# Rounded rows and remainders of one batch laid under each other on chip, so that two groups of heads are stacked by one matmul each for keys and queries

## The chip, the cores and the metric

The kernel runs on the 8 cores of one Trainium2 chip. Every core has its own four of the 32 batches and the same weights; the cores exchange nothing. The time is device microseconds of the slowest core. Three runs of the kernel before took 82.58, 83.12 and 86.59 us, median 83.12.

A core has a matrix engine (TensorE: PE for its matmuls, PEld for its weight loads), VectorE (DVE), ScalarE (ACT), GpSimd (POOL) and SyncE (SP), which here issues all DMAs in one program order.

## The reference, cut to what matters

One transformer block, for 32 batches of 64 rows (channels) by 256 columns. First a cross attention with 8 heads of 8 channels: queries from the layer-normed `x`, keys and values from the context, a rotary embedding on queries and keys, a softmax over 256 positions. Then a mixture of 8 small experts of 176 hidden units, two of them chosen for a row.

```python
x = x + tanh(g_xattn) * attention(layernorm(x), ctx, Wq, bq, Wk, bk, Wv, bv, Wo, bo)
x = x + tanh(g_ffn)   * experts(layernorm(x), Wg, W1, W2, W3)

# attention, per batch and head (K_CH = 8)
q = rotary(split_heads(Wq @ x + bq)); k = rotary(split_heads(Wk @ c + bk)); v = split_heads(Wv @ c + bv)
p = softmax(q @ k.T / sqrt(8)); out = Wo @ join_heads(p @ v) + bo
```

## The kernel before, in words

A core's four batches are two pairs; the 128 rows of a pair are the 64 channels of its batch 0 above the 64 channels of its batch 1. Queries and keys after the rotary embedding are kept as two parts each: `kq_hi`, rounded to the matrix engine's 32-bit format, and `kq_lo`, the remainder. For pair 1 ScalarE rounds (`round_kq`, line 561) and GpSimd takes the remainder (`lo`, line 987).

The attention goes through eight groups, n = 0 to 7, of four heads. Group n belongs to pair n // 4, and g = n % 4 says which: g = 0 and 1 are batch 0, g = 2 and 3 batch 1. So groups 6 and 7 are the heads of batch 1 of pair 1.

A group begins with a stacking. `stack_k(n)` and `stack_q(n)` (lines 301 and 319) multiply a 0/1 selection matrix out of `sel_r` with the 128 rows of the pair, which spreads the group's channels over the partitions that the scores want: for each of its heads a block of 32 partitions with 24 rows, which are the rounded rows and remainders in three combinations. As rounded rows and remainders are two tensors on the same partitions, that takes two matmuls for keys (line 315) and two for queries (line 325), which are added up in PSUM. Half of the rows of each matrix, those of the other batch, are multiplied by zero.

ScalarE copies the result to `kqS` (`copy_kq`, line 569). SP then moves the group's four 24-row key blocks out of `kqS` into `kM`, each head in its own block with zeros around it: four DMAs of 24 KB (`mask_k`, line 241, the DMAs in line 249). `kM` has three buffers, so `mask_k(n)` waits until `score_t` of group n - 3 has run.

Then, per head: `score` (line 340) gives scores with queries down the partitions, VectorE takes each row's negated maximum (`row_max`, line 769), `add_max` (line 350) adds the maxima to the stacked queries, ScalarE copies them (`copy_qm`, line 586), `score_t` (line 364) gives the scores transposed with the maximum already off, ScalarE takes the exponential (`expo`, line 592), and `weigh` (line 378) multiplies with the values. After every second group VectorE divides by the softmax's sums (`normalise`, lines 778 to 789; the division is the product in line 785).

The groups overlap in an order written out by hand, separately for each engine. In iteration n of TensorE's loop (lines 486 to 502) stand, in this order, `score_t(n-1, 0)`, the stacking of group n + 2, `score(n, 2)`, `score_t(n-1, 1)`, `score(n, 3)`, `score_t(n-1, 2)`, `weigh(n-2)`, `add_max(n)`, `score(n+1, 0)`, `score_t(n-1, 3)`, `score(n+1, 1)`. So groups 6 and 7 are stacked in iterations 4 and 5. Two score banks alternate: `score` of a head waits for `row_max` of two heads before it.

SP's order is: the inputs, four pieces of the experts' up weights (`w_raw`), `mask_k(1)`, and then for n = 2 to 7 `mask_k(n)` followed by one more weight piece (`load_up` in line 239, later `load_down` in line 253). All of these stand in one queue, and a wait holds what is behind it.

GpSimd splits the weight pieces into rounded values and remainders meanwhile (lines 998 and 1002). The experts follow the attention, and TensorE does hardly anything but their matmuls from 48.5 us on.

Of the kernel before, what the change touches and what calls it, by code (L numbers as in the profile page):

```python
# [17 lines left out]
F32 = mybir.dt.float32  # L18
F32R = mybir.dt.float32r
# [3 lines left out]
ACT = mybir.ActivationFunctionType  # L23
# [3 lines left out]
B_ALL, C, T = 32, 64, 256  # L27
# [3 lines left out]
P = 128  # L31
PAIRS = B // 2
GH = 4
GPP = 2 * HEADS // GH
# [54 lines left out]
def build(nc, xc_in, w_proj, table, late, w_up, w_down, out):  # L89
    xc_d = xc_in.rearrange("(n b) c t -> n (b c) t", b=2)  # L90
    o_d = out.rearrange("(n b) c t -> n (b c) t", b=2)
    with ExitStack() as stack:
        def sb(name, shape, dt=F32):
            return stack.enter_context(nc.sbuf_tensor(name, shape, dt))
# [4 lines left out]
        def sem(name):  # L99
            return stack.enter_context(nc.semaphore(name))  # L100
# [8 lines left out]
        ident, iota8 = tab[:, A_ID:A_ID + P], tab_l[:, L_IOTA:L_IOTA + E]  # L109
        wo, gts, wv = tab_l[:, L_WO:L_WO + C + 1], tab_l[:, L_GATES:L_GATES + 2], tab_l[:, L_WV:L_WV + P]  # L110
        sel_r = sb("sel_r", [P, 4, GPP, P], F32R)
        ident_r, zeros_b = sb("ident_r", [P, P], F32R), sb("zeros_b", [P, 512], BF16)
        tg, tgo, tgh = sb("tg", [P, 2]), sb("tgo", [P, 1]), sb("tgh", [P, 1])
        powers, table_loaded = sb("powers", [P, 1]), sb("table_loaded", [P, 1])
# [9 lines left out]
        kq_hi, kq_lo = (sb(n, [P, PAIRS, 2, T], F32R) for n in ("kq_hi", "kq_lo"))  # L124

        vE = sb("vE", [P, PAIRS, TC, 2, 2 * GH, Q])
        kqS = sb("kqS", [P, 2, 2, T], F32R)
        kM = sb("kM", [P, KBUF, GH, T], F32R)
        qM = sb("qM", [P, 2, T], F32R)
# [40 lines left out]
        sel_ready, k_zeroed2 = sem("sel_ready"), sem("k_zeroed2")  # L170
# [5 lines left out]
        k_proj, q_proj, v_proj = sem("k_proj"), sem("q_proj"), sem("v_proj")  # L176
        rope = [sem("rope0"), sem("rope1")]
        k_hi0, k_rest, q_hi0 = sem("k_hi0"), sem("k_rest"), sem("q_hi0")
        hi_rounded, lo_split = sem("hi_rounded"), sem("lo_split")
        rope_copied, v_copied = sem("rope_copied"), sem("v_copied")  # L180
        k_stacked, q_stacked = sem("k_stacked"), sem("q_stacked")
# [17 lines left out]

        WARM_START, WARM_X, WARM_K, WARM_Q = 9, 1, 1, 1  # L200
        UP_EARLY, GATE = 4, 12
        ROPE_K, ROPE_Q, ROPE_1 = 3, 6, 6

        def q_stack(n):

            return stk[n % STK][:, 0:T]

        def k_stack(n):

            return (stk[n % STK] if n else st_bank[0])[:, T:2 * T]  # L210

        def kM_rows(j):

            return slice(Q * j, Q * j + MROW)

        def load_raw(i):

            return w_raw[:, i % RAW, 0:LOAD + (E if i < KD else 0)]

        def up_piece(t, i):  # L220
            return t[:, up_at(i):up_at(i + 1)]

        def dn_piece(t, i):
            return t[:].rearrange("p c t -> p (c t)")[:, i * LOAD:(i + 1) * LOAD]
# [3 lines left out]
        @block.sync  # L228
        def _(sp):
            sp.dma_start(xc[:, 0].rearrange("p i t -> p (i t)"), xc_d[0]).then_inc(x_in[0], 16)  # L230
            sp.dma_start(wp[:], w_proj).then_inc(wp_in, 16)
            sp.dma_start(tab[:], table).then_inc(tab_in, 16)
            sp.dma_start(xc[:, 1].rearrange("p i t -> p (i t)"), xc_d[1]).then_inc(x_in[1], 16)
            sp.dma_start(tab_l[:], late).then_inc(late_in, 16)

            def load_up(i):
                if i >= RAW:
                    sp.wait_ge(up_split, 1 + i - RAW)
                sp.dma_start(load_raw(i), up_piece(w_up, i)).then_inc(up_in[i], 16)

            def mask_k(n):

                sp.wait_ge(q_copied, n + 1)
                if n < KBUF:
                    sp.wait_ge(k_ones, GH * KBUF)
                if n >= KBUF:
                    sp.wait_ge(scored_t, 4 * (n - KBUF) + 4)
                for j in range(GH):
                    sp.dma_start(kM[kM_rows(j), n % KBUF, j, :].bitcast(F32), kqS[kM_rows(j), n % 2, 1, :].bitcast(F32)).then_inc(k_moved[n - 1][j], 16)

            def load_down(i):
                sp.wait_ge(up_split, 1 + UP_LOADS + i - RAW)
                sp.dma_start(load_raw(UP_LOADS + i), dn_piece(w_down, i)).then_inc(dn_in[i], 16)

            for i in range(UP_EARLY):
                load_up(i)
            mask_k(1)
            for n in range(2, GROUPS):
                mask_k(n)
                i = UP_EARLY + n - 2  # L260
                if i < UP_LOADS:
                    load_up(i)
                else:
                    load_down(i - UP_LOADS)
            for i in range(UP_EARLY + GROUPS - 2 - UP_LOADS, DN_LOADS):
                load_down(i)
            for p in range(PAIRS):
                sp.wait_ge(out_ready, p + 1)
                sp.dma_start(o_d[p], res[:, p, :]).then_inc(stored, 16)
            sp.wait_ge(stored, 16 * PAIRS)  # L270

        @block.tensor
        def _(pe):
# [27 lines left out]
            def stack_k(n):  # L301
                p, g = n // GPP, n % GPP
                if n == 0:
                    pe.wait_ge(sel_ready, 3)
                    pe.wait_ge(rope[0], 2)
                elif n == 2:
                    pe.wait_ge(rope_copied, 2)
                elif n == GPP:
                    pe.wait_ge(lo_split, 2)
                if n >= STK:  # L310
                    pe.wait_ge(qm_copied, n - STK + 1)
                for part, src in enumerate((kq_hi, kq_lo)):
                    if n == 0:
                        pe.wait_ge((k_hi0, k_rest)[part], 1)
                    mm = pe.matmul(k_stack(n), sel_r[:, 2 + part, g, :], src[:, p, 0, :],
                                   start=(part == 0), stop=(part == 1), skip_group_check=True)
                mm.then_inc(k_stacked, 1)

            def stack_q(n):

                p, g = n // GPP, n % GPP
                for part, src in enumerate((kq_hi, kq_lo)):
                    if n == 0:
                        pe.wait_ge((q_hi0, rope[0])[part], (1, ROPE_Q + 1)[part])
                    mm = pe.matmul(q_stack(n), sel_r[:, part, g, :], src[:, p, 1, :],
                                   start=(n == 0 and part == 0), stop=(part == 1), skip_group_check=True)
                mm.then_inc(q_stacked, 1)
# [225 lines left out]
        def _(act):  # L553
# [7 lines left out]
            def round_kq(i):  # L561
                act.wait_ge(rope[1], 3 * i + 3)
                nc.scalar.activation(kq_hi[:, 1, i, :], rot_a[:, 1, i, :], ACT.Identity).then_inc(hi_rounded, 1)
# [5 lines left out]
            def copy_kq(n):  # L569
                act.wait_ge(q_stacked, n + 1)  # L570
                if n >= 2:
                    act.wait_ge(scored, 4 * (n - 2) + 4)
                nc.scalar.activation(kqS[:, n % 2].rearrange("p a t -> p (a t)"), stk[n % STK][:],
                                     ACT.Identity).then_inc(q_copied, 1)
# [7 lines left out]
            def copy_qm(n):  # L582
                act.wait_ge(m_added, n + 1)
                if n >= 2:
                    act.wait_ge(scored_t, 4 * (n - 2) + 4)
                nc.scalar.activation(qM[:, n % 2, :], q_stack(n), ACT.Identity).then_inc(qm_copied, 1)  # L586

            def expo(n, h):
                act.wait_ge(scored_t, 4 * n + h + 1)
                if n >= 2:  # L590
                    act.wait_ge(pv_done, n - 1)
                nc.scalar.activation(probs[:, n % 2, h, :, :].rearrange("p s t -> p (s t)"), st_bank[h % 2][:],  # L592
                                     ACT.Exp, scale=SCALE).then_inc(exp_done, 1)
# [28 lines left out]
            def ones(buf, done, j):  # L622
                act.wait_ge(*done)
                rows = slice(Q * j, Q * j + Q)
                nc.scalar.activation(kM[rows, buf, j, :], kM[rows, buf, (j + 1) % GH, :].bitcast(F32),  # L625
                                     ACT.Identity, bias=1.0).then_inc(k_ones, 1)

            def select(r, kinds):
# [5 lines left out]
                                     ident.rearrange("p (j c) -> p j c", c=KCH).unsqueeze(1).to_broadcast([P, 2, P // KCH, KCH]),  # L634
                                     ACT.Identity).then_inc(sel_ready, 1)

            for j in range(GH):
                ones(0, (k_zeroed, 1), j)
            for j in range(GH):
# [28 lines left out]
            for n in range(1, GROUPS - 1):  # L668
                expo(n - 1, 0)
                expo(n - 1, 1)  # L670
                if n == 1:
                    round_kq(1)
                if n + 2 < GROUPS:
                    copy_kq(n + 2)
                expo(n - 1, 2)
                copy_qm(n)
                expo(n - 1, 3)


            last = GROUPS - 1  # L680
# [432 lines left out]
```

## Time and profile before

| | |
|---|---|
| median of three runs | 83.12 us (82.58 to 86.59) |
| the profiled execution | 82.17 us |
| span of its slowest core, core 1 | 80.4 us |
| spans of its other cores | 78.9 to 80.0 us |
| PE busy, PEld busy | 71.6 us (89%), 57.8 us (72%) |
| DVE busy, ACT busy, POOL busy | 57.7 us (72%), 44.3 us (55%), 45.6 us (57%) |
| granted clock of TensorE | 0.998 to 1.000 of full speed on all cores |
| row maxima (line 769), 32 of them | 20.8 us of DVE |
| exponentials (line 592), 32 of them | 18.6 us of ACT |
| DMA, all queues | 6.60 MB in 3751 packets |

A row of a timeline gives start and length in us from the first instruction of that core, engine, line, operation, output and inputs with their shapes, how many instructions are merged into it, and in brackets how long the engine sat idle before it and what released it. SPq is SyncE's queue: the time that it took to issue a DMA, not the transfer. The rest of the execution's 82.17 us lies around the span: 82.17 - 80.4 = 1.77 us.

### The profile page before, as it was taken

How to read it: one execution, taken by the hardware profiler on the slowest of the kernel's cores; microseconds unless marked ns; L12 is line 12 of the kernel's file. 1: busy time of each engine (PE TensorE's matmuls, PEld its weight loads, DVE VectorE, ACT ScalarE, POOL GpSimd, SP SyncE). 2: the span in 40 equal slices, each digit the busy share in tenths (PEclk: the TensorE clock that was granted, in tenths of full speed). 3: DMA queues.
4: the chain of work that ended last, by engine and by line, in shares of the span. 5: the costliest groups of instructions: out<-in, count | busy, mean ns of one | idle time of the engine just before them, and what ended most of it. 6: DMA issues, size and time to landing. Idle time of an engine off the chain costs nothing.

```text
span 80.4 us, 1647 instructions; the slowest of 8 cores (78.9 to 80.4 us)
## 1 busy us (share of the span) xinstructions
PE 71.6 (89%) x540; PEld 57.8 (72%) x540; DVE 57.7 (72%) x140; ACT 44.3 (55%) x96; POOL 45.6 (57%) x56
## 2 busy tenths in 40 slices
PE   4995997986999879999879999999989999999970
PEld 1353785965969476777646558876979999999960
DVE  4486787686858449785999764879997888297520
ACT  6986977488887847787753591722224322234200
POOL 7960538869999999999991334008599700000000
PEclk9999999999999999999999999999999999999999
DMA  0979991010616334353519700000000000001001
GB/s 6 285 125 251 269 330 63 25 36 26 190 47 155 81 63 149 51 190 48 180 33 255 273 1 12 0 0 0 0 0 0 8 0 0 0 0 65 0 0 65
DMA packets 3751, 6.60 MB, mean 82 GB/s; under 512 B 640, under 2 KB 1696, under 8 KB 3744
## 3 DMA queue, kind: packets, MB, share of 16 engines
q1 hardware_dynamic: 3744, 6.51, 29.8%
q8 instruction: 4, 0.07, 0.3%
q14 instruction: 3, 0.02, 0.2%
HBM read 5.55 MB, written 0.26 MB: 72 GB/s over the span
## 4 chain that ended last, share of the span: by engine, by line
PE 58%; DVE 17%; DMA 13%; issue 4%; SPq 2%; ACT 2%; DVEq 0%
DMA tab_l<-in_late_dram 8%; PE pv_bank L378 8%; PE s_bank L400 8%; PE s_bank L340 7%; PE st_bank L364 7%; PE stk_bank L400 6%; DVE mpl L769 5%; PE pv_bank L447 5%; DMA kM<-kqS 5%; PE aux L447 5%; PE st_bank L437 2%; DVE oT L785 2%; DVE h L859 2%; DVE oT L778 2%; PE stk_bank L350 2%
## 5 line engine op out<-in xcount | busy, mean ns | idle before, releaser
L769 DVE TENSOR_REDUCE mpl<-s_bank 128x2 fp32r<-128x512 f32 x32 | 20.8, 683 | 7.6 <-PE s_bank L340 7.3
L592 ACT ACTIVATE probs<-st_bank 128x512 f32<-128x512 f32 x32 | 18.6, 598 | 8.0 <-PE st_bank L364 7.3
L340 PE MATMUL s_bank<-kM,kqS 128*128 128x256 f32 x64 | 13.9, 302 | 1.9 <-DVE mpl L769 0.9
L1002 POOL TENSOR_TENSOR wup_lo<-w_raw,wup_hi 128x704 fp32r<-128x704 f32 (+1 forms) x8 | 13.6, 1700 | 0.7
L364 PE MATMUL st_bank<-qM,kM 128*128 128x256 f32 x64 | 13.4, 291 | 0.5 <-ACT qM L586 0.5
L340 PEld LDWEIGHTS s_bank<-kM,kqS 128*128 128x128 f32 x64 | 9.8, 189 | 3.2 <-issue 2.1
L364 PEld LDWEIGHTS st_bank<-qM,kM 128*128 128x128 f32 x64 | 9.9, 189 | 1.7 <-ACT qM L586 0.9
L378 PE MATMUL pv_bank<-probs,vE 128*32 128x256 f32 x128 | 8.6, 385 | 0.0
L1011 POOL TENSOR_TENSOR wdn_lo<-w_raw,wdn_hi 128x704 fp32r<-128x704 f32 x4 | 6.8, 1699 | 1.7 <-DVE oT L785 1.5
L617 ACT ACTIVATE hT_hi<-st_bank 128x512 fp32r<-128x512 f32 (+1 forms) x6 | 3.4, 563 | 7.0 <-PE st_bank L437 6.9
L998 POOL TENSOR_SCALAR wup_hi<-w_raw 128x704 fp32r<-128x704 f32 (+1 forms) x8 | 6.2, 779 | 0.1
L1007 POOL TENSOR_SCALAR wdn_hi<-w_raw 128x704 fp32r<-128x704 f32 x4 | 3.2, 790 | 5.4 <-DVE oT L785 5.3
L277 PE MATMUL s_bank<-zeros_b 128*128 128x512 bf16 x12 | 5.1, 565 | 1.2 <-DVE zeros_b L874 1.2
L378 PEld LDWEIGHTS pv_bank<-probs,vE 128*32 128x32 f32 x128 | 3.3, 109 | 2.5 <-ACT probs L592 0.2
L625 ACT ACTIVATE kM<-kM 32x256 fp32r<-32x256 f32 x12 | 5.0, 413 | 0.3
L610 ACT ACTIVATE rot_a<-s_bank 128x352 f32<-128x352 f32 x4 | 1.9, 462 | 5.5 <-PE s_bank L400 5.5
L867 DVE TENSOR_TENSOR hT_lo<-st_bank,hT_hi 128x512 fp32r<-128x512 f32 (+1 forms) x6 | 3.8, 639 | 1.2 <-ACT hT_hi L617 1.2
L400 PE MATMUL s_bank<-wup_hi,xT_hi 128*128 128x352 f32 (+1 forms) x16 | 4.2, 343 | 0.0
L400 PE MATMUL stk_bank<-wup_hi,xT_hi 128*128 128x352 f32 x16 | 4.2, 341 | 0.0
L962 POOL TENSOR_SCALAR veps<-mv 128x1 f32<-128x1 f32 x4 | 0.9, 224 | 5.6 <-DVE mv L801 3.5
L400 PE MATMUL s_bank<-wup_lo,xT_hi 128*128 128x352 f32 (+1 forms) x16 | 3.9, 324 | 0.0
L400 PE MATMUL s_bank<-wup_hi,xT_lo 128*128 128x352 f32 (+1 forms) x16 | 3.9, 324 | 0.0
(140 smaller groups left out, 167.2 us busy)
## 6 DMA issues: line engine op xcount, KB each, us to landing
w_raw<-in_w_up_dram SPq DMA_DIRECT2D x6, 352.0 KB, 4.1
w_raw<-in_w_down_dram SPq DMA_DIRECT2D x4, 352.0 KB, 4.2
w_raw<-in_w_up_dram SPq DMA_DIRECT2D x2, 356.0 KB, 7.8
kM<-kqS SPq DMA_DIRECT2D x28, 24.0 KB
xc<-in_xc_dram SPq DMA_DIRECT2D x2, 256.0 KB, 4.5
tab<-in_table_dram SPq DMA_DIRECT2D x1, 322.5 KB, 5.1
wp<-in_w_proj_dram SPq DMA_DIRECT2D x1, 256.0 KB, 3.4
out_dram<-res SPq DMA_DIRECT2D x2, 128.0 KB, 1.7
```

The source lines that it names most:

```text
L277: pe.matmul(to[:], zeros_b[:, 0:P], zeros_b[:], start=True, stop=True)
L340: mm = pe.matmul(s_bank[h % 2][:, t * T:(t + 1) * T], kqS[:, n % 2, 0, t * P:(t + 1) * P], kM[:, n % KBUF, h, :], start=True, stop=True)
L364: mm = pe.matmul(st_bank[h % 2][:, s * T:(s + 1) * T], kM[:, n % KBUF, h, s * P:(s + 1) * P], qM[:, n % 2, :], start=True, stop=True)
L378: mm = pe.matmul(pv_bank[Q * j:Q * j + Q, 0:T], vE[:, p, s, e, b * GH + j, :], probs[:, n % 2, j, s, :], start=(e == 0 and s == 0), stop=( ...
L400: mm = pe.matmul(to, a[i](k), b[j](k), start=(first and n == 0 and k == 0), stop=(last and n == 2 and k == KD - 1))
L447: mm = pe.matmul(y_bank[p][:, 0:T], a[:, j % HBUF, i * P:(i + 1) * P], w[:, b0 + i, :], start=(b0 + i == 0 and m == 0), stop=(b0 + i == FC ...
L592: nc.scalar.activation(probs[:, n % 2, h, :, :].rearrange("p s t -> p (s t)"), st_bank[h % 2][:], ACT.Exp, scale=SCALE).then_inc(exp_done, 1)
L625: nc.scalar.activation(kM[rows, buf, j, :], kM[rows, buf, (j + 1) % GH, :].bitcast(F32), ACT.Identity, bias=1.0).then_inc(k_ones, 1)
L769: nc.vector.tensor_reduce(mpl[:, n % 2, :, Q * h + MROW:Q * h + MROW + 1].rearrange("p t o -> p (t o)"), s_bank[h % 2][:].rearrange("p (t ...
L998: nc.gpsimd.tensor_scalar(up_piece(wup_hi, i), load_raw(i), 1.0, 0.0, ALU.mult, ALU.add).then_inc(up_rounded, 1)
L1002: nc.gpsimd.tensor_tensor(up_piece(wup_lo, i), load_raw(i), up_piece(wup_hi, i).bitcast(F32), ALU.subtract).then_inc(up_split, 1)
L1011: nc.gpsimd.tensor_tensor(dn_piece(wdn_lo, i), load_raw(UP_LOADS + i), dn_piece(wdn_hi, i).bitcast(F32), ALU.subtract).then_inc(dn_split, 1)
```

## The change: what it does

A new tensor `kq_b1` takes the 64 rows of batch 1 of pair 1 twice: its upper 64 partitions are a copy of these rows of `kq_hi`, its lower 64 partitions of these rows of `kq_lo`. Two DMAs from on-chip memory to on-chip memory, 64 rows of 2 KB each, make the copies. They stand in SP's order behind `mask_k(3)` and ahead of the weight piece that followed it, and wait for both remainders of pair 1 (`lo_split`).

A new selection matrix `sel_b` has the rows of `sel_r` for groups 6 and 7: the half for rounded rows on top, that for remainders below. ScalarE copies it in two instructions of 64 partitions by 512 columns (`select_b`), at the ends of iterations 1 and 2 of its loop.

Groups 6 and 7 are then stacked by one matmul for keys and one for queries. `stack_k(6)` and `stack_k(7)` wait for `sel_b` and for both DMAs.

```diff
+        MOVE_BEHIND = 3
...
+            def move_b1():
+
+                sp.wait_ge(lo_split, 2)
+                for part, src in enumerate((kq_hi, kq_lo)):
+                    sp.dma_start(kq_b1[part * C:(part + 1) * C].bitcast(F32).rearrange("p i t -> p (i t)"),
+                                 src[C:P, 1].bitcast(F32).rearrange("p i t -> p (i t)")).then_inc(b1_moved, 16)
...
             for n in range(2, GROUPS):
                 mask_k(n)
+                if n == MOVE_BEHIND:
+                    move_b1()
                 i = UP_EARLY + n - 2
...
             def stack_k(n):
...
+                if n >= GPP + 2:
+                    pe.wait_ge(sel_b_ready, 2)
+                    pe.wait_ge(b1_moved, 32)
+                    pe.matmul(k_stack(n), sel_b[:, 1, g % 2, :], kq_b1[:, 0, :], start=True, stop=True,
+                              skip_group_check=True).then_inc(k_stacked, 1)
+                    return
...
             def stack_q(n):
...
+                if n >= GPP + 2:
+                    pe.matmul(q_stack(n), sel_b[:, 0, g % 2, :], kq_b1[:, 1, :], start=False, stop=True,
+                              skip_group_check=True).then_inc(q_stacked, 1)
+                    return
...
+            def select_b(b):
+
+                act.wait_ge(sel_ready, 3)
+                rows = slice(b * C, (b + 1) * C)
+                nc.scalar.activation(sel_b[rows].rearrange("p a g c -> p a (g c)"),
+                                     sel_r[rows, b::2, 2 * b:2 * b + 2, :].bitcast(F32).rearrange("p a g c -> p a (g c)"),
+                                     ACT.Identity).then_inc(sel_b_ready, 1)
...
                 expo(n - 1, 3)
+                if n in (1, 2):
+                    select_b(n - 1)
```

## Rows read from the trace of the kernel before

**Rows 1.** Spans of three cores: span and mean granted clock of TensorE.
```profile
core 1: 80.4 us, clock 0.998
core 2: 80.0 us, clock 1.000
...
core 5: 79.6 us, clock 1.000
```

**Rows 2.** Chain of waits of core 1, iterations 3 and 4: start, length, what.
```profile
24.57 0.02 SPq L247
...
24.61 3.96 DMA kM<-kqS
...
30.80 0.14 issue
```

**Rows 3.** Timeline of TensorE's matmuls on core 1, iterations 3 and 4.
```profile
27.41 0.44 PE L350 MATMUL stk_bank<-ident_r,mpl 128*128 128x128 f32 x2
28.61 0.51 PE L340 MATMUL s_bank<-kM,kqS 128*128 128x256 f32 x2 [0.77 <-DMA kM<-kqS]
...
30.93 0.47 PE L340 MATMUL s_bank<-kM,kqS 128*128 128x256 f32 x2 [0.16 <-DVE mpl L769]
```

**Rows 4.** Timeline of SP's queue on core 1.
```profile
2.09 0.43 SPq L233 DMA_DIRECT2D xc<-in_xc_dram  x1
...
20.64 3.03 SPq L249 DMA_DIRECT2D kM<-kqS  x4
23.70 0.56 SPq L239 DMA_DIRECT2D w_raw<-in_w_up_dram  x1
24.61 3.38 SPq L249 DMA_DIRECT2D kM<-kqS  x4
```

**Rows 5.** DMA issues of core 1 between 23 and 25 us: KB, us to landing.
```profile
w_raw<-in_w_up_dram SPq DMA_DIRECT2D x1, 352.0 KB, 3.7
```

**Rows 6.** DMA issues of the whole span, from the page: KB, us to landing.
```profile
out_dram<-res SPq DMA_DIRECT2D x2, 128.0 KB, 1.7
```

**Rows 7.** Chain of waits of core 2, iteration 3.
```profile
25.49 3.33 DMA kM<-kqS
```

**Rows 8.** Timeline of GpSimd on core 1: remainders of pair 1.
```profile
18.92 1.42 POOL L989 TENSOR_TENSOR kq_lo<-rot_a,kq_hi 128x256 fp32r<-128x256 f32 x2
```

**Rows 9.** Timeline of TensorE's matmuls on core 1, iteration 5.
```profile
33.85 0.28 PE L315 MATMUL stk_bank<-kq_hi,sel_r 128*128 128x256 f32 x1
...
34.31 0.40 PE L340 MATMUL s_bank<-kM,kqS 128*128 128x256 f32 x2
...
34.79 0.45 PE L340 MATMUL s_bank<-kM,kqS 128*128 128x256 f32 x2
```

**Rows 10.** Timeline of VectorE on core 1, iteration 5: second row maximum of group 5.
```profile
33.94 0.68 DVE L769 TENSOR_REDUCE mpl<-s_bank 128x2 fp32r<-128x512 f32 x1
```

**Rows 11.** Timeline of ScalarE on core 1, iterations 2 and 3.
```profile
22.20 0.60 ACT L592 ACTIVATE probs<-st_bank 128x512 f32<-128x512 f32 x1 [0.35 <-PE st_bank L364]
...
25.99 0.60 ACT L592 ACTIVATE probs<-st_bank 128x512 f32<-128x512 f32 x1 [0.33 <-PE st_bank L364]
```

**Rows 12.** Timeline of VectorE on core 1, iteration 6.
```profile
40.07 1.71 DVE L785 TENSOR_TENSOR oT<-oT,rden 128x128 f32<-128x128 f32 x1
```

**Rows 13.** Timeline of GpSimd on core 1, the same stretch.
```profile
39.94 1.69 POOL L1002 TENSOR_TENSOR wup_lo<-w_raw,wup_hi 128x704 fp32r<-128x704 f32 x1
```

**Rows 14.** Timeline of VectorE on core 3, iteration 6.
```profile
39.34 0.28 DVE L785 TENSOR_TENSOR oT<-oT,rden 128x128 f32<-128x128 f32 x1
...
40.62 1.29 DVE L769 TENSOR_REDUCE mpl<-s_bank 128x2 fp32r<-128x512 f32 x2 [0.52 <-PE s_bank L340]
```

**Rows 15.** Timeline of VectorE on core 2, iteration 6.
```profile
40.32 0.64 DVE L785 TENSOR_TENSOR oT<-oT,rden 128x128 f32<-128x128 f32 x1
```

**Rows 16.** Timeline of GpSimd on core 2, the same stretch.
```profile
40.90 1.70 POOL L1002 TENSOR_TENSOR wup_lo<-w_raw,wup_hi 128x704 fp32r<-128x704 f32 x1
```

**Rows 17.** Timeline of TensorE on core 1, iteration 6: the output projection of pair 0.
```profile
42.31 0.65 PE L386 MATMUL aux<-att,tab_l 128*64 128x256 f32 x4 [0.53 <-DVE att L789]
```

More of the change, by code:

```diff
@@ L111, in build @@
         sel_r = sb("sel_r", [P, 4, GPP, P], F32R)
+        sel_b = sb("sel_b", [P, 2, 2, P], F32R)
         ident_r, zeros_b = sb("ident_r", [P, P], F32R), sb("zeros_b", [P, 512], BF16)
@@ L126, in build @@
         vE = sb("vE", [P, PAIRS, TC, 2, 2 * GH, Q])
+        kq_b1 = sb("kq_b1", [P, 2, T], F32R)
         kqS = sb("kqS", [P, 2, 2, T], F32R)
@@ L178, in build @@
         k_hi0, k_rest, q_hi0 = sem("k_hi0"), sem("k_rest"), sem("q_hi0")
+        b1_moved, sel_b_ready = sem("b1_moved"), sem("sel_b_ready")
         hi_rounded, lo_split = sem("hi_rounded"), sem("lo_split")
```

## The prediction, made before the changed kernel was run

> **What bounds the kernel now.** I read the spans of the cores first, then the chain of waits of the slowest, then the timelines of the engines that the change touches.
>
> The spans differ by core: core 1 ends last, core 2 0.4 us earlier [rows 1]. The time is that of whichever core is last, so what happens to core 2 counts too.
>
> In the attention, from 16 to 46 us, the chain is mostly TensorE's matmuls, so four matmuls less could show. But it leaves TensorE at three places near the change. In iteration 3 it goes through SP: `score(4,0)` would follow `add_max(3)` (two matmuls from 27.41, 0.27 us until the next can start, so 27.7) and starts at 28.61, having waited 0.77 us for the first key block of group 4 [rows 3]. That DMA was issued at 24.61, the moment the `kM` buffer came free, and landed 3.96 us later [rows 2]. Core 2 shows the same with 3.33 us [rows 7]. Ahead of it in SP's queue stands a 352 KB weight piece, issued at 23.70 [rows 4], landed 3.7 us later, at 27.40 [rows 5]. SP itself is nearly full: four key blocks take 3.03 us and a weight piece 0.56; between 24.26 and 24.61 it has 0.35 us to spare [rows 4].
>
> In iterations 4 and 5 the chain touches VectorE's row maxima, and in iteration 6 a product of VectorE, line 785: 1.71 us on core 1 [rows 12] where core 3 has 0.28 [rows 14]. On core 1 a GpSimd product with two on-chip inputs ran from 39.94 to 41.63 [rows 13], and VectorE's ended at 41.78, 0.15 after it. So the later one waited for the other's whole instruction.
>
> **What is removed.** Four matmuls with their weight loads. On core 1 the four stacking matmuls of group 7 start at 33.85 and what follows them at 34.31 [rows 9]: 0.46 us, 0.115 each. Two less is 0.23 us for each group, 0.46 in all, and that is the most that TensorE can gain here.
>
> Little of it reaches the end. In iteration 4, `score(4,3)` started at 30.93 after 0.16 us of waiting for a row maximum [rows 3], and that maximum depends on `score(4,0)`, ahead of the stacking. 0.23 us less in between makes the wait 0.39. Gain 0. In iteration 5, `score(5,3)` at 34.79 [rows 9] needs the second row maximum of group 5, which ends at 33.94 + 0.68 = 34.62 [rows 10]. From a maximum's end to the matmul behind it pass about 0.13 (in iteration 4 the step from 30.80 [rows 2]), so it could start at 34.75 at best. Gain 0.04, which I leave out; the upper bound is 0.23, for a core where VectorE is not that close.
>
> **What is added on ScalarE.** Two copies of 64 x 512. No row has one; the exponential of 128 x 512 takes 0.60 [rows 11], and I take that (below it lies half, by the partitions; above, two of them). The first stands ahead of `expo(1,0)`, the second ahead of `expo(2,0)`. Behind each is an idle stretch of ScalarE, 0.35 and 0.33 us [rows 11]. So at most 0.60 - 0.35 = 0.25 and 0.60 - 0.33 = 0.27 pass on to `score_t`, which waits for the exponentials, together 0.52 at `score(4,0)`. That is less than the 0.77 us it waits anyway on core 1, and less than what the DMAs add below. Cost 0 while that wait stands; without it, up to 0.52.
>
> **What is added on SP.** First the wait: the remainders end at 18.92 + 1.42 = 20.34 [rows 8], over 3 us before SP gets there, so 0. Then two issues. No row shows a 64-row DMA inside the chip. The nearest is the 128-row load with the same 2 KB rows: 0.43 [rows 4]. The other end is a key block, on-chip too but of 24 rows: 3.03 / 4 = 0.76 with its gap [rows 4]. I take 0.43 + 0.04 gap, as row length and an even row count match; both ends stay in the range. The Trainium skill (DMA: Bandwidth & Descriptors, "Why a DMA increments its semaphore by 16 and not by 1") says that such a DMA uses the largest number of engines up to 16 that divides both sides' rows and that the issuing queue itself writes the rest of the count. By that rule 64 rows go like 128, and 24 rows (12 engines) are a costlier case, which speaks for 0.43.
>
> So the weight piece is issued at 23.70 + 2 x 0.47 = 24.64, 0.94 late, and `mask_k(4)` at 24.64 + 0.60 = 25.24, 0.63 late, as the 0.35 us to spare absorb the rest. Behind that wait `score(4,0)`, and `load_up(6)` and `mask_k(5)`; these two have slack (`mask_k(5)` waits for a matmul right behind `score(4,0)`), and the weight pieces are needed by GpSimd only microseconds later.
>
> How late the key block lands: by its own issue 0.63; if it lands behind the weight piece, 0.94. The rows are for the second: the block landed 3.96 and 3.33 us after issue [rows 2, 7], 1.17 us after the weight piece on core 1 [rows 5]. The Trainium skill (the same page, "Queues, rings and completion order") says that each DMA engine consumes its descriptors in ring order; by it the block stays behind the weight piece and the delay is 0.94, without it 0.63. I take 0.94 at `score(4,0)`; with issues of 0.79 each the weight piece is 1.58 late, the upper end. The moves themselves land long before 29.7, when `stack_k(6)` needs them: TensorE's new waits cost 0.
>
> **Where that goes.** GpSimd's chain of weight splits does not move. So each core's VectorE comes 0.94 late to line 785 and meets another phase of GpSimd. Core 2: line 785 at 40.32 + 0.94 = 41.26 [rows 15] falls into the GpSimd product of 40.90 to 42.60 [rows 16] and ends at 42.75, 1.49 us instead of 0.64. On core 3 the next row maximum still had 0.52 us to spare after 0.28 [rows 14], so 0.80 is free: 0.69 more. Core 2 ends at 80.0 + 0.94 + 0.69 = 81.6, for any delay between 0.6 and 1.6, as GpSimd sets it. Core 1: at 41.01 it still falls into the product that blocks it now and ends at 41.78 as before; TensorE's 0.53 us of waiting [rows 17] shrinks, and core 1 loses 0 to 0.5. Another core at 79.6 [rows 1] with one worst collision (1.69 + 0.15 - 0.80 = 1.04) ends at 81.6 as well.
>
> Sum: span 81.6 against 80.4, +1.2; 82.17 + 1.2 = 83.4 for the profiled execution. That execution is 0.95 under the median of the three runs; put on the median it would be 84.3. **I say 83.6**, nearer the first, because an execution like the median's probably has a collision already (an estimate).
>
> **Rivals.** (A) The forecast: key blocks of group 4 late, +0.5 to +1.6, 82.7 to 83.8. (B) Hidden: the block's landing is held by something that does not move with SP, or the last core's collision goes away as much as the delay adds. For it: core 1's block landed 1.17 us after the weight piece, later than a place right behind it explains, and core 1 is partly absorbed. Against: core 2 has no such cushion. 0 to +0.5, so 82.2 to 82.7. (C) Slower than 2%: the moves fill the DMA engines longer than they take to issue. Place: the same rings, ahead of the weight piece. Price: a 128 KB store takes 1.7 us to land [rows 6]; two in a row, 3.4, would push the weight piece and the block behind it by up to 3.4 - 0.94 = 2.5 us; with 2.3 core 2's line 785 comes after GpSimd's product, it ends at 80.0 + 2.3 = 82.3, time 84.1. It decides once the two transfers outlast 2.1 us. Against: the stores' 1.7 is mostly latency, which overlaps. (D) TensorE's saving shows and the block is not late: 82.17 - 0.46 = 81.7.
>
> **Chances.** A 0.62, B 0.18, C 0.16, D 0.04. About 2% (1.7 us) is what a measurement of this kernel can tell from no change. Faster by more needs more than D gives: 0.03. Slower by more is C and a tail of A, on cores whose collisions add up: 0.20. Within: 0.77. The range: from B's lower half, 82.3, to the upper end of the issue price put on the median, 83.12 + 1.8 (79.6 + 1.58 + 1.04 = 82.2, 1.8 over 80.4), 84.9.
>
> **What would show it.** SP: two moves of about 0.43 us between `mask_k(3)` and the weight piece, `mask_k(4)` some 0.6 us later against `score_t(1,3)`. TensorE: the wait before `score(4,0)` longer than 0.77 on core 1 and present on all cores; the waits before `score(4,3)` near 0.4; no wait at `stack_k(6)`. VectorE: line 785 of 1.5 us on another core than core 1. I am wrong if the key block of group 4 lands as before, if ScalarE's copies hold up iterations 2 and 3 by over 0.5 us, or if issues cost 0.7 or more.

## The result: 2.2% slower, and the profile after

The changed kernel takes 84.05 us (median of ten runs, 83.61 to 84.42). Ten runs of the kernel before have a median of 82.25 us. The ratio is 1.0221, with a 95% interval from 1.0186 to 1.0255, so it is slower by 1.5 to 2.1 us, and the 2% line lies inside the interval. The ratios here and below leave out executions that were slow as a whole or on one core, such as the 86.59 us of the kernel before and three of the eight of `e3_one_matmul_only`, the traced one among them. The profiled execution took 83.82 us with a span of 82.0.

The spans of three cores after (columns: core, span, mean granted clock of TensorE), which answer to [rows 1]:

```profile
core 1: 82.0 us, clock 1.000
...
core 4: 81.9 us, clock 1.000
...
core 7: 80.4 us, clock 1.000
```

All cores have become longer, by about 1 us (core 5) to 2.9 (core 4), 1.8 in the mean. The share line of the chain of waits, from the profile's page before and then after:

```profile
PE 58%; DVE 17%; DMA 13%; issue 4%; SPq 2%; ACT 2%; DVEq 0%
...
PE 50%; DVE 16%; DMA 12%; SPq 7%; issue 6%; ACT 5%; DVEq 0%; ACTq 0%
```

SPq, the time in which the chain runs through SyncE's issuing, has gone from 2% to 7%. Where that comes from is in SP's queue on core 1 (start, length in us; compare [rows 4]):

```profile
21.62 3.03 SPq L260 DMA_DIRECT2D kM<-kqS  x4
24.69 0.57 SPq L249 DMA_DIRECT2D kq_b<-kq_hi  x1
25.30 0.57 SPq L249 DMA_DIRECT2D kq_b<-kq_lo  x1
25.92 0.58 SPq L243 DMA_DIRECT2D w_raw<-in_w_up_dram  x1
26.60 3.12 SPq L260 DMA_DIRECT2D kM<-kqS  x4
```

The two moves take 0.57 us each, not 0.43. Against the first issue of `mask_k(3)`, the weight piece starts 25.92 - 21.62 = 4.30 us later, where it was 23.70 - 20.64 = 3.06 [rows 4], and `mask_k(4)` 4.98 us later, where it was 3.97. There is no room left in front of the weight piece, and the spare 0.35 us behind it has gone as well. `score(4,0)` follows. The chain of waits of core 1 has this DMA and, further on, the product of `normalise` (line 818, which was 785):

```profile
26.60 3.62 DMA kM<-kqS
...
33.78 1.46 DVE oT L818
```

TensorE on core 1 (in brackets the idle time before and what ended it; compare [rows 3] and [rows 9]):

```profile
27.74 0.47 PE L387 MATMUL st_bank<-qM,kM 128*128 128x256 f32 x2 [0.34 <-ACT probs L615]
...
29.14 0.44 PE L373 MATMUL stk_bank<-ident_r,mpl 128*128 128x128 f32 x2
30.26 0.50 PE L363 MATMUL s_bank<-kM,kqS 128*128 128x256 f32 x2 [0.69 <-DMA kM<-kqS]
...
31.32 0.28 PE L328 MATMUL stk_bank<-kq_b,sel_b 128*128 128x256 f32 x1
31.43 0.27 PE L342 MATMUL stk_bank<-kq_b,sel_b 128*128 128x256 f32 x1
...
32.58 0.47 PE L363 MATMUL s_bank<-kM,kqS 128*128 128x256 f32 x2 [0.22 <-DVE mpl L802]
```

The first row is new: a `score_t` waits for an exponential, as ScalarE's copies have made the exponentials late. `add_max(3)` itself therefore starts 29.14 - 21.62 = 7.52 us behind `mask_k(3)`, where it was 27.41 - 20.64 = 6.77. So TensorE comes 0.75 us late to the place where it waits for the key block, and still waits 0.69 us there, for the block is later still.

The stacking of group 6 is one matmul for keys and one for queries, waits for nothing, and the wait for the row maximum behind it has 0.22 us, more than the 0.16 of [rows 3]. From `score(4,0)` to `score(4,3)` it is 32.58 - 30.26 = 2.32 us, and in the kernel before 30.93 - 28.61 = 2.32 as well: the saved time is idle time.

Then the second part of the loss. VectorE and GpSimd on core 1, iteration 4 (the first row is VectorE's product, the second GpSimd's):

```profile
33.70 1.53 DVE L818 TENSOR_TENSOR oT<-oT,rden 128x128 f32<-128x128 f32 x1
...
33.37 1.72 POOL L1035 TENSOR_TENSOR wup_lo<-w_raw,wup_hi 128x704 fp32r<-128x704 f32 x1
```

And on core 0, iteration 6:

```profile
40.58 1.77 DVE L818 TENSOR_TENSOR oT<-oT,rden 128x128 f32<-128x128 f32 x1
...
40.50 1.70 POOL L1035 TENSOR_TENSOR wup_lo<-w_raw,wup_hi 128x704 fp32r<-128x704 f32 x1
```

A product that takes 0.28 us alone [rows 14] starts while GpSimd's runs and ends about 0.15 us after it (33.70 + 1.53 = 35.23 against 35.09; 42.35 against 42.20). In the kernel before only core 1 had such a full collision [rows 12, 13]; the other products there take 0.28 to 0.88 us. Now each core has one: cores 1, 4 and 6 in the first `normalise` (1.53, 1.55, 1.42 us), the other five in the second (1.53 to 1.77). The Trainium skill (SBUF — State Buffer, "SBUF: two separate sides") says that a VectorE operation with two on-chip inputs and a GpSimd operation that reads on-chip memory lock each other out for the whole instruction, whichever starts first. These rows agree with it.

The following table was worked out from the traces: for each kernel the mean over its eight cores, less that of the kernel before, of two stretches. The first is from the issue of `mask_k(3)` to `score(4,0)`, 7.40 us before. (`score(4,0)` counts from its weight load.) The second adds up two stretches that hold the two products: from `score(4,0)` to the start of the first `row_max` of group 5, and from `score(6,0)` to the start of the first `row_max` of group 7 (4.72 + 4.83 us before).

| kernel | time ratio (95%) | to `score(4,0)` | the two products' stretches |
|---|---|---|---|
| after | 1.0221 (1.0186 to 1.0255) | +0.92 | +0.61 |
| `e1_moves_only` | 1.0277 (1.0236 to 1.0318) | +1.35 | +0.49 |
| `e4_small_moves` | 1.0280 (1.0206 to 1.0354) | +1.38 | +0.62 |
| `e2_selects_only` | 1.0028 (0.9992 to 1.0065) | +0.35 | -0.10 |
| `e3_one_matmul_only` | 1.0037 (0.9990 to 1.0083) | -0.08 | -0.09 |
| `e5_load_first` | 1.0210 (1.0132 to 1.0287) | +0.70 | +0.30 |
| `e6_late_load` | 1.0110 (1.0028 to 1.0192) | +0.34 | -0.10 |
| `e7_before_late_load` | 1.0026 (0.9985 to 1.0066) | -0.39 | -0.10 |
| `e10_act_queue` | 1.0183 (1.0112 to 1.0254) | +0.66 | +0.74 |
| `e8_yield` | 1.0160 (1.0082 to 1.0239) | +0.99 | -0.06 |
| `e9_before_yield` | 0.9969 (0.9942 to 0.9996) | -0.09 | -0.10 |
| `e11_all_hidden` | 0.9930 (0.9892 to 0.9968) | -0.38 | -0.04 |
| `e12_before_early` | 0.9905 (0.9872 to 0.9939) | -0.39 | -0.10 |

For the change the two columns give 1.53 us. The rest of its 1.77 us in the mean span is 0.33 at the start, as `mask_k(3)` itself comes at 20.6 to 21.6 us, 20.5 to 21.5 before, and -0.09 elsewhere. No instruction of the change stands ahead of `mask_k(3)`, and in the traces of kernels without the moves its mean goes from 20.9 to 21.3 us anyway (21.2 in the change), so the 0.33 is not put down to the change. (-0.10 in the last column is core 1's collision of [rows 12] that is gone, spread over eight cores.)

The same traces give the time from the issue of group 4's first key block to its landing, mean of eight cores (lowest to highest): 3.34 us before (2.89 to 3.96) and 3.30 after (2.96 to 3.74). With no weight piece ahead of it, it is 1.95 to 1.97 in `e12_before_early` and `e7_before_late_load` (1.92 to 2.02), and 2.35 in `e6_late_load` and `e11_all_hidden` (2.26 to 2.44), where the two moves stand ahead of it.

### The profile page after: what moved, and what is told of

The parts are those of the page before. It is cut to its first block, busy times and chain, and to the rows that moved or that the text cites. A ratio compares the mean times of both kernels' runs of the same rounds, so it can differ in the third digit from the quotient of the medians.

```text
span 82.0 us, 1645 instructions; the slowest of 8 cores (80.4 to 82.0 us)
## 1 busy us (share of the span) xinstructions
PE 72.4 (88%) x536; PEld 57.6 (70%) x536; DVE 57.7 (70%) x140; ACT 45.4 (55%) x98; POOL 45.6 (56%) x56
## 3 DMA queue, kind: packets, MB, share of 16 engines
q1 hardware_dynamic: 3904, 6.77, 29.1%
## 4 chain that ended last, share of the span: by engine, by line
PE 50%; DVE 16%; DMA 12%; SPq 7%; issue 6%; ACT 5%; DVEq 0%; ACTq 0%
DMA tab<-in_table_dram 8%; PE s_bank L423 7%; PE s_bank L363 6%; PE pv_bank L401 6%; DVE mpl L802 6%; PE stk_bank L423 6%; PE st_bank L387 5%; PE pv_bank L470 5%; PE aux L470 5%; DMA kM<-kqS 4%; SPq L260 4%; PE st_bank L460 2%; DVE h L892 2%; DVE oT L818 2%; ACT kM L648 2%
## 5 line engine op out<-in xcount | busy, mean ns | idle before, releaser
L802 DVE TENSOR_REDUCE mpl<-s_bank 128x2 fp32r<-128x512 f32 x32 | 20.9, 683 | 7.9 <-PE s_bank L363 7.6
```

What stands on the lines that cost most here:

```text
L802: nc.vector.tensor_reduce(mpl[:, n % 2, :, Q * h + MROW:Q * h + MROW + 1].rearrange("p t o -> p (t o)"), s_bank[h % 2][:].rearrange("p (t ...
```

## The experiments

Each is timed against the kernel before on the same chip.

### One part at a time

**The moves alone.** `select_b` and the new branches of `stack_k` and `stack_q` are taken out; groups 6 and 7 are stacked as before.

```diff
 def stack_k(n):
-    if n >= GPP + 2:
-        pe.wait_ge(sel_b_ready, 2)
-        pe.wait_ge(b1_moved, 32)
...
-    if n in (1, 2):
-        select_b(n - 1)
```

> The two moves stand in SP's order as in the change; no selection copies on ScalarE, and groups 6 and 7 are stacked by two matmuls each as before. Theory (the moves make the weight piece and the key blocks of group 4 late, and VectorE's product then meets another phase of GpSimd): almost the whole loss, ratio 1.017 to 1.024, score(4,0) about 0.9 us later after mask_k(3) than before. Rival 1 (ScalarE's selection copies): no loss, ratio 1.000. Rival 2 (the waits and the form of the one-matmul stacking): no loss, 1.000.

Measured 1.0277, above the expected 1.024: the whole loss comes from two DMAs whose result nobody reads. It is even 0.5 us more than the full change, though the intervals overlap. On core 1 of this kernel the wait at `score(4,0)` is 1.49 us, on core 0 it is 2.18. On core 1 the clock falls after it (granted clock in the column behind POOL; the engines' columns are busy us and instructions):

```profile
29.00:30.00 1.00, 0.00 (x0) 0.00 (x0) 0.00 (x0) 0.38 (x1) 1.00 (x1) 1.00 0.19 59
30.00:31.00 1.00, 0.55 (x4) 0.55 (x4) 0.00 (x0) 0.00 (x0) 0.92 (x3) 0.89 0.09 25
31.00:32.00 1.00, 1.00 (x6) 1.00 (x6) 0.97 (x3) 0.55 (x1) 1.00 (x1) 0.50 0.61 67
...
34.00:35.00 1.00, 1.00 (x13) 0.69 (x16) 1.00 (x3) 0.99 (x3) 1.00 (x1) 0.90 0.09 25
```

TensorE did nothing in the stretch from 29 to 30 us, and from 31 to 34 us the clock granted is 0.50, the lower level of 1.2 GHz; two score matmuls there take 0.63 us, where they take 0.40 at full clock. In three of the four runs the core that ends last has a mean clock of 0.979 or 0.978; in the fourth such a core ends level with one at 1.000. Core 0, with the longer wait, shows no such stretch. So a wait for a DMA can bring a second cost, and on which core it comes isn't set by its length alone.

**The copies alone.** Only `select_b`, at its two places; no moves, stacking as before.

```diff
 expo(n - 1, 3)
+if n in (1, 2):
+    select_b(n - 1)
```

> Only the two selection copies on ScalarE, no moves, stacking as before. Theory: they are hidden in ScalarE's idle time and in the wait before score(4,0), ratio 0.998 to 1.004. Rival 1 (ScalarE): ratio 1.015 or more, with waits of score_t for the exponentials in iterations 2 and 3.

1.0028, which is not told from no change; but `score(4,0)` comes 0.35 us later in the mean, and waits for no DMA on any core. ScalarE on the core that ended last:

```profile
22.29 0.62 ACT L652 ACTIVATE sel_b<-sel_r 64x512 fp32r<-64x512 f32 x1
...
26.56 0.63 ACT L652 ACTIVATE sel_b<-sel_r 64x512 fp32r<-64x512 f32 x1
```

A copy of 64 partitions takes 0.62 us, no less than `copy_kq` with its 128 partitions by 512 columns (0.59 in the kernel before). The cost without cover comes out of the table: 7.75 us to `score(4,0)` here, 7.01 in `e12_before_early`, where neither copies nor a DMA wait stand there. That is 0.74 us, more than the bound of 0.52 in the prediction; 0.39 of it is hidden, for so much the key block costs the kernel before in the mean (7.40 - 7.01).

**The saving alone.** Groups 6 and 7 are stacked from rounded rows only, one matmul each, without moves and copies; the remainders of these groups are left out.

```diff
-for part, src in enumerate((kq_hi, kq_lo)):
+one = n >= GPP + 2
+for part, src in enumerate((kq_hi,) if one else (kq_hi, kq_lo)):
```

> Groups 6 and 7 are stacked by one matmul each for keys and queries out of the rounded rows alone; the remainders of these groups are left out. No moves, no copies. Theory: VectorE's row maxima hold iterations 4 and 5, so of the 0.46 us of matmuls next to nothing comes back, ratio 0.997 to 1.001. Rival (the saving reaches the end): 0.46 us of 82.2, ratio 0.994.

1.0037 (0.9990 to 1.0083). The 0.46 us of matmuls, 0.6%, don't reach the end: a gain of 0.1% at most is inside the interval.

### Issue time, or bytes?

**Small moves.** The moves alone, each of 64 rows of 512 bytes, a quarter of the bytes.

```diff
-sp.dma_start(kq_b1[part * C:(part + 1) * C]..., src[C:P, 1]...)
+sp.dma_start(kq_b1[part * C:(part + 1) * C, 0, 0:128].bitcast(F32),
+             src[C:P, 1, 0, 0:128].bitcast(F32)).then_inc(b1_moved, 16)
```

> As the moves alone, but each moves 64 rows of 512 B instead of 2 KB, a quarter of the bytes. If the time that SP takes to issue them is the cost, ratio 1.012 to 1.022 (issues of 0.43 to 0.57 us each as before). If the time that the transfers take on the DMA engines is the cost, most of the loss goes: ratio 1.000 to 1.008.

1.028, above both forecasts, and nothing gained on `e1_moves_only`. SP's queue on the core that ended last, and the DMA issues there (KB each, us to landing):

```profile
26.05 0.57 SPq L249 DMA_DIRECT2D kq_b<-kq_hi  x1
26.66 0.58 SPq L249 DMA_DIRECT2D kq_b<-kq_lo  x1
...
kq_b<-kq_hi SPq DMA_DIRECT2D x1, 32.0 KB, 1.9
```

The issue takes 0.57 us for 32 KB as for 128 KB. The landing is 1.9 us after it, and 2.3 with all the bytes in `e1_moves_only`. A quarter of the bytes lands 0.4 us sooner and wins nothing, so the bytes of the moves are not the cost; rival C's price, two transfers of 1.7 us in a row that fill the engines, isn't paid.

**The weight piece ahead of the moves.** Same DMAs, another order behind `mask_k(3)`.

```diff
 mask_k(n)
-if n == MOVE_BEHIND:
-    move_b1()
...
     load_down(i - UP_LOADS)
+if n == MOVE_BEHIND:
+    move_b1()
```

> The change with one swap in SP's order: the weight piece first, then the two moves, then mask_k(4). The piece is issued on time, the key blocks of group 4 some 0.9 us late. If the landing of the weight piece sets when the key block lands (it is behind it on the DMA engines), score(4,0) is 0 to 0.5 us late and the ratio 1.002 to 1.012. If the key block's own issue sets it, nothing is won: ratio 1.018 to 1.026.

A miss: 1.021, not 1.002 to 1.012. The weight piece goes out in time, but `mask_k(4)` is issued 4.95 us after `mask_k(3)` in the mean, as late as in the change (4.98), and the chain of the last core, core 3, has the same long landing:

```profile
26.20 3.67 DMA kM<-kqS
```

So it isn't the piece's lateness alone: the key block comes late by its own issue too. But the cores differ. On five of the eight `score(4,0)` no longer waits for the block, which lands 2.7 to 3.0 us after its issue, and what is left there is the copies' delay. The other three (landing after 3.5 to 3.7 us, waits of 0.54 to 0.68) have a collision in the first `normalise` and are the three that end last.

**The moves on ScalarE's queue.** SP's order is that of before; ScalarE issues both moves behind the second copy's place in iteration 2.

```diff
-                if n == MOVE_BEHIND:
-                    move_b1()
...
+                if n == 2:
+                    move_b1()    # act.wait_ge(lo_split, 2), act.dma_start(...)
```

> The change with the two moves issued by ScalarE, behind its selection copies of iteration 2, so that SP's order is that of before. Theory: the key blocks are no longer late, but ScalarE loses about 1.1 us more in iteration 3, of which its idle time of 0.3 us covers a part: ratio 1.004 to 1.014. If the moves cost what they cost by their transfers, whoever issues them: 1.018 or more.

Again worse than expected, 1.0183, and where the rival had put it; but the trace doesn't show the rival's mechanism. ScalarE's queue, TensorE's waits and the chain of waits on core 6, which ended last:

```profile
25.17 0.50 ACTq L655 DMA_DIRECT2D kq_b<-kq_hi  x1
25.70 0.61 ACTq L655 DMA_DIRECT2D kq_b<-kq_lo  x1
```

```profile
27.46 0.47 PE L378 MATMUL st_bank<-qM,kM 128*128 128x256 f32 x2 [0.62 <-ACT probs L606]
...
29.47 0.51 PE L354 MATMUL s_bank<-kM,kqS 128*128 128x256 f32 x2 [0.17 <-DMA kM<-kqS]
```

```profile
25.20 4.23 DMA kM<-kqS
```

`mask_k(4)` is issued 4.14 us after `mask_k(3)`, only 0.14 later than before and as in `e2_selects_only`. The moves do hold the key block up: it lands 3.45 us after its issue in the mean, 2.85 in `e2_selects_only`. But core 6 is the only one where TensorE waits for it, 0.17 us. What makes `score(4,0)` late on all eight cores is ScalarE: in iteration 3 TensorE waits 0.60 to 0.63 us for an exponential, 0.34 to 0.35 in `e2_selects_only`. So of the 0.66 us at `score(4,0)` 0.35 are the copies, and the other 0.31 come with the issuing on ScalarE. The collisions add 0.74: seven cores have a product of 1.65 to 1.76 us in the second `normalise`, core 6 one of 1.79 in the first. The expectation had left them out.

The Trainium skill (DMA: Bandwidth & Descriptors, "Issuing engines are not separate DMA queues") says that DMAs of all issuing engines run on the same 16 DMA engines and interleave, and that another issuer saves only the issuing time, "which is usually small relative to the DMA itself". The first half agrees with the later landing in this run. As to the second, a move's issue is 0.57 us of the 2.3 that it takes to land, and in this place that is not small: 1.2 us of issuing stood in a queue with 0.35 us to spare [rows 4].

**No weight piece ahead.** The change, but nothing except the moves stands between `mask_k(3)` and `mask_k(4)`; that weight piece and all later ones go one group later. `e7_before_late_load` is the kernel before with that order.

```diff
+MOVED_LOAD = 3
...
-i = UP_EARLY + n - 2
+if n == MOVED_LOAD:
+    continue
+i = UP_EARLY + n - 2 - (n > MOVED_LOAD)
```

> The change with the weight piece that stood behind the moves put off until behind mask_k(4), and each later piece by one group as well. SP then issues mask_k(4) only 0.3 us later than before, with no weight piece ahead of it. Theory: the key block lands about 2.1 us after its issue, near 27.1 on the clock of core 1's trace before, ahead of add_max(3)'s end, so score(4,0) waits for no DMA; ratio 0.996 to 1.004. If something else of the change costs the time (the one-matmul form, TensorE's waits), the ratio stays above 1.012.

> The kernel before with the same order of the weight pieces, as the counterpart. Theory: the waits of 0 to 0.77 us before score(4,0) go, ratio 0.993 to 0.999; then the change done in this order is worth the ratio of the two. If the weight piece did not hold the key block up, 1.000.

1.0110 and 1.0026, both above what was expected. In `e6_late_load` `mask_k(4)` is 0.35 us later than before (4.35 us behind `mask_k(3)`), and TensorE doesn't wait for it:

```profile
28.92 0.44 PE L376 MATMUL stk_bank<-ident_r,mpl 128*128 128x128 f32 x2
29.19 0.45 PE L366 MATMUL s_bank<-kM,kqS 128*128 128x256 f32 x2
```

The full collisions have gone with the delay (no product over 0.9 us). What stays is the copies' 0.34 and a new loss near the end, about 0.4 us in the mean, which the timeline of GpSimd on the last core names:

```profile
45.47 0.78 POOL L1043 TENSOR_SCALAR wdn_hi<-w_raw 128x704 fp32r<-128x704 f32 x1 [2.18 <-DMA w_raw<-in_w_down_dram]
46.32 0.23 POOL L998 TENSOR_SCALAR veps<-mv 128x1 f32<-128x1 f32 x1
46.63 0.57 POOL L1000 TENSOR_TENSOR rstd<-veps,powers 128x1 f32<-128x1 f32 x1
```

A late weight piece held GpSimd for 2.18 us, and the second layer norm's small operations stood queued behind it. `e7_before_late_load` has the same at 1.62 us and loses about 0.2 there, half of the 0.39 that it gains at `score(4,0)`; the order of the pieces wasn't free, as both expectations had taken it to be. Against each other the two kernels differ by 1.0110 / 1.0026 = 1.008, 0.7 us, and by 0.34 + 0.39 = 0.73 at `score(4,0)`: with nothing to cover them, that is the copies.

### The collisions by themselves

GpSimd waits for the two products ahead of the splits that run into them, in the change and in the kernel before.

```diff
+if i in (4, 7):
+    pool.wait_ge(norm_steps, 3 if i == 4 else 7)
```

> The change, with GpSimd held ahead of two of its long weight splits (pieces 4 and 7) until VectorE's product of normalise, the first or the second, is done. Nothing else differs. GpSimd has 2.6 us to spare behind its last split. Theory (the delay of 0.9 us at score(4,0) brings VectorE's product into GpSimd's split, mean 0.6 us over the cores): the product takes at most 0.9 us on every core, the delay itself stays, ratio 1.008 to 1.016. Rival (the collisions only take the place of other waits): no difference to the change, 1.019 or more.

> The kernel before with the same two waits on GpSimd. Theory: only one core of eight collides for long in the profiled execution, but the slowest core counts: ratio 0.990 to 1.000. If the port collisions are worth nothing, 1.000 or a little over.

1.016 and 0.9969. VectorE's products in `e8_yield` on the core that ended last, and GpSimd's split behind the first, which now waits:

```profile
33.72 0.28 DVE L818 TENSOR_TENSOR oT<-oT,rden 128x128 f32<-128x128 f32 x1
41.74 0.28 DVE L818 TENSOR_TENSOR oT<-oT,rden 128x128 f32<-128x128 f32 x1
...
34.09 1.72 POOL L1035 TENSOR_TENSOR wup_lo<-w_raw,wup_hi 128x704 fp32r<-128x704 f32 x1 [1.04 <-DVE oT L818]
```

With one exception (0.44 on core 5) all sixteen products of the two `normalise` steps take 0.28 us. What is left of the loss is `score(4,0)`, +0.99. 0.6 us of the change's 1.8 were the collisions, by the table; the times agree with that (2.2% to 1.6%), though their intervals overlap. In `e9_before_yield` no product takes more than 0.87 us, and the interval (0.9942 to 0.9996) lies just under 1: without its worst collisions the kernel before is some 0.25 us faster too.

### A version that pays for nothing

The early weight pieces are five instead of four, so that no later piece is late; behind `mask_k(3)` stand only the moves; the copies stand ahead of iteration 1, where ScalarE is idle. `e12_before_early` is the kernel before with that order of weight pieces, with nothing at all behind `mask_k(3)`.

```diff
-UP_EARLY, GATE = 4, 12
+UP_EARLY, GATE = 5, 12
+EMPTY = 3
...
-i = UP_EARLY + n - 2
+if n == EMPTY:
+    continue
+i = UP_EARLY + n - 2 - (n > EMPTY)
...
+select_b(0)
+select_b(1)
...
-if n in (1, 2):
-    select_b(n - 1)
```

> The change with its costs taken off the path: the fifth weight piece is loaded with the first four, so that all later pieces come one group earlier and the slot behind mask_k(3) holds the two moves alone; the selection copies stand in ScalarE's 1.27 us idle stretch before copy_kq(2). Theory: no late key block, no late copies, the matmul saving of 0.05 us as before lost: ratio 0.993 to 1.003, and the same as e12 within 0.004. Rival (the one-matmul stacking itself costs): 0.01 over e12.

> The kernel before with the same order of weight pieces (the fifth early, nothing behind mask_k(3) but mask_k(4)). Theory: the waits of up to 0.77 us before score(4,0) go, no weight piece is late: ratio 0.991 to 0.999. If the fifth piece at the start holds up the first key blocks or the late inputs, 1.002 or more.

0.9930 and 0.9905, 81.50 and 81.49 us: less than 1% faster than the kernel before, but both intervals lie under 1. SP's queue of `e11_all_hidden`:

```profile
24.53 0.57 SPq L250 DMA_DIRECT2D kq_b<-kq_hi  x1
25.14 0.58 SPq L250 DMA_DIRECT2D kq_b<-kq_lo  x1
25.82 3.15 SPq L261 DMA_DIRECT2D kM<-kqS  x4
29.02 0.56 SPq L244 DMA_DIRECT2D w_raw<-in_w_up_dram  x1
```

and of `e12_before_early`, where two groups' key blocks follow each other directly:

```profile
21.70 7.01 SPq L250 DMA_DIRECT2D kM<-kqS  x8
28.76 0.51 SPq L240 DMA_DIRECT2D w_raw<-in_w_up_dram  x1
```

The moves take their 1.2 us here too, but the place of a weight piece's issue (0.56) and the spare time hold nearly all of it, and the key block lands 2.35 us after its issue, early enough. The gain of 0.6 to 0.8 us fits the 0.39 us that the key block costs the kernel before and the 0.25 of its collisions; the two were not taken apart here. The stacking by one matmul adds nothing to it: with it and without it the time is the same.

## Why the prediction was right in its direction and too small

**TensorE's saving, 0:** right. `e3_one_matmul_only` by itself shows no gain, and `score(4,3)` comes 2.32 us behind `score(4,0)` as before. The wait for the row maximum grew less than forecast (0.22, not 0.39).

**ScalarE's copies, 0 while the DMA wait stands:** covered in the change, but mis-sized. They cost 0.74 to 0.75 us where nothing covers them, above the bound of 0.52, and the prediction's own sign of being wrong, copies that hold up iterations 2 and 3 by over 0.5 us, came true. Nor is core 1's wait of 0.77 us that of the other cores: the idle time before `score(4,0)` is 0 to 0.27 on them. Alone the copies delay `score(4,0)` by 0.35 us, though that doesn't show clearly in the time. In the change the key block is later still on every core, on two of them by 0.02 to 0.03 us. For the same reason the wait there is 0.69 us on core 1 and not longer than 0.77, as the prediction's sign had it.

**SP's issues, 0.43 each:** mis-sized; the rows show 0.57. The nearest row was chosen by row length, and the rule of the Trainium skill that the prediction cites was taken to speak for it; but 64 rows inside the chip hold the queue for 0.57 us, the 128 rows of the same length that the forecast went by for 0.43. The other end, 0.76, was about as far off. The weight piece came 1.24 us late on core 1 instead of 0.94, `mask_k(4)` 0.98 in the mean instead of 0.63.

**The key block of group 4, 0.94 late:** 0.92 at `score(4,0)` in the mean, and the agreement is partly luck. On core 1 the block had landed 1.17 us after the weight piece, and the forecast kept that distance. In the change it landed 0.4 us after the piece (25.92 + 3.9 = 29.8, against 26.60 + 3.62 = 30.22):

```profile
w_raw<-in_w_up_dram SPq DMA_DIRECT2D x1, 352.0 KB, 3.9
```

So issues that were taken too small and a distance that was taken to stay made up for each other. On all eight cores the block lands behind the piece, by 0.2 to 0.4 us, but from its own issue it takes as long as before (3.30 for 3.34), so it is about as late as its issue, 0.98 us. `e5_load_first` shows that the piece's place isn't all of it, and `e6_late_load` and `e12_before_early` that without the piece the wait is gone.

**The collisions, core 2 and perhaps another core, +0.69 to +1.04:** the mechanism and the price were right, the cores were not all seen, and this step failed. For core 2 the forecast was a product of 1.49 us and an end at 81.6; measured are 1.62 us and 81.4. But the same 0.9 us brought every core's product under one of GpSimd's, in the first `normalise` or the second, and the prediction looked at the second alone. The rows before had shown it for core 1 (VectorE, then GpSimd):

```profile
32.05 0.36 DVE L785 TENSOR_TENSOR oT<-oT,rden 128x128 f32<-128x128 f32 x1
...
32.36 1.72 POOL L1002 TENSOR_TENSOR wup_lo<-w_raw,wup_hi 128x704 fp32r<-128x704 f32 x1
```

32.05 + 0.94 = 32.99 lies inside 32.36 to 34.08. So core 1 lost its old collision and got a new one in the first `normalise` (33.70). Behind `mask_k(3)` it lost 0.7 us, near the forecast's 0 to 0.5; that it ended last, 1.6 us later than before, comes with its start, as its `mask_k(3)` was 0.98 us later in this execution (21.62 for 20.64), which no instruction of the change precedes. The other seven cores lost 1.2 to 1.9 us behind `mask_k(3)`. When nearly all cores have the delay and a full collision, any of them that starts late ends late; that this is why the medians differ by 1.8 us and not by the 1.2 of the forecast is argued and not shown.

The time of 84.05 us lies in the range (82.3 to 84.9); the single figure, 83.6, was 0.45 too low. The outcome with the most chance, within 2%, was just missed if one goes by the point (2.2%), and the interval doesn't decide it. Of the rivals, B and D fell with the +0.92. C's mechanism is not what costs the time: fewer bytes win nothing (`e4_small_moves`), and moves on another queue hold the key block up by 0.6 us but make TensorE wait for it on one core only (`e10_act_queue`).

**What stays open.** `e1_moves_only` and `e4_small_moves` have `score(4,0)` 0.4 us later than the full change at the same issue times, as their key blocks land 3.7 us after the issue and not 3.3; the clock bears on their last cores, not on this. Why the block lands sooner with the copies wasn't tried. Nor is it known why one core's clock falls after a wait and another's doesn't.

## What to carry to other kernels

Price a small DMA by the issuing queue's time, here about 0.6 us for 32 KB and for 128 KB alike, and compare that with the spare time in the queue's period before putting it ahead of something that TensorE waits for. When a stretch is delayed, look at every later operation of the delayed engine that shares a port with another engine's long one, on every core: the delay that costs 0.9 us by itself cost 0.6 more in collisions, and a delay of 0.7 us from another engine cost 0.7 more. Take a matmul's saving from the path only where TensorE isn't waiting right behind it. And when a time falls where a rival had put it, look in the trace whether the rival's wait is there: `e10_act_queue` has the time and not the wait.

## What the runs showed that was not expected

- A DMA of 64 rows inside the chip holds SP for 0.57 to 0.58 us with rows of 512 bytes as with rows of 2 KB; those of 24 rows hold it for 0.71 to 0.75.
- The first key block of group 4, 24 KB inside the chip, lands 1.9 to 2.0 us after its issue with nothing large ahead of it, and 2.4 to 4.4 us after it behind a 352 KB weight piece.
- A ScalarE copy of 64 partitions by 512 columns takes 0.62 us, no less than the 0.60 of an exponential of 128 partitions by 512 [rows 11].
- After a wait of TensorE of 1.49 us the granted clock was 0.50 for over three microseconds on one core; after one of 2.18 us on another core of the same execution it stayed at 1.00.
